# Attention and mixture-of-experts layer on one core: transposes set one by one among the matmuls of the attention steps with three and four key tiles, and the fourth flip set behind the output projection

## The chip, the cores and the metric

The kernel runs on one core of one Trainium2 chip. The time is the device time of one execution in microseconds (us), median of several executions. TensorE is called PE in the rows, and its weight loads PEld; VectorE is DVE, ScalarE ACT, GpSimd POOL, SyncE SP.

## The reference, cut to what matters

The input is 4 batches of 512 tokens with 256 numbers each. A layer norm is followed by attention with 16 query heads and 4 key/value heads of 128, causal inside each batch, then an output projection and the residual; a second layer norm is followed by 8 experts with top-2 routing and 2 shared experts. The change touches attention alone:

```python
q = rms_norm((x @ Wq).reshape(Bx, Sx, H, D), gq)
k = rms_norm((x @ Wk).reshape(Bx, Sx, KV, D), gk)
v = (x @ Wv).reshape(Bx, Sx, KV, D)
attn = jnp.einsum('bqhd,bkhd->bhqk', q, k) * scale     # k, v repeated for 4 heads each
attn = softmax(where(causal, attn, -inf))
out = jnp.einsum('bhqk,bkhd->bqhd', attn, v).reshape(Bx, Sx, H * D)
return out @ Wo
```

## The kernel before, in words

Attention comes first (about 602 us), then the experts. The tokens are 16 tiles of 128 (TILES), four for each batch (QT). A **step** s is one token tile t = s // 4 with one key/value head g = s % 4 and its group of four query heads (GROUP), so there are 64 steps, and 16 to a batch. A tile sees t % 4 + 1 key tiles (`keys_of`, line 63), so the scores of a head are 128, 256, 384 or 512 columns wide.

Every matmul is done three times (`product`, L1476): an operand is split in a high and a low part, and low x high, high x low and high x high are added in one PSUM bank. They are at L1478, L1479 and L1480, whatever they compute, so rows are told apart by tile names: scores<-kT,qT are the scores, shared<-w,xnT the projections, summed<-wo,oT the output projection, mixed<-pT,v the product of probabilities and values. Transposes are matmuls against an identity: shared<-ident,q_tok (L1491, tile QT), shared<-ident,kn (KT), shared<-ident,xn (XT), and flip<-ident,probs (L1565), a **flip**: it turns one key tile of the probabilities of four heads in four transposes. A projection ("Q", "K" or "V") is 6 matmuls of 512 columns, one of them for each pair of a row tile k and a part; an output projection of one step (`project_out`, L1494) is 12 matmuls of 256 columns; a mix of one key tile (`mix`, L1569) is 3 of 512.

TensorE's order is written by hand (L1643 to L1675). Step s makes the scores of step s and the flips and mixes of step m = s - 2 (LAG). It goes: scores of heads 0 and 1; `early` fills (QT of the next step; in the last step of a tile KT and QT of the next tile); the flips of key tiles 0 and 1; scores of heads 2 and 3; `middle` fills (one or two projections for later steps); the flips of key tiles 2 and 3; the output projection of the tile before; `late` fills (XT, in the first step of a tile); the mixes of all key tiles. In the last step of a tile (g = 3) the output projection comes ahead of the flips of tiles 2 and 3, and the projection behind them. In the last step of a batch ("wraps") all four scores come first.

The banks (PSUM): two `shared` in turn for the fills, two `scores` in turn for the heads, two `flip` in turn for the flips, one `mixed`, one `summed`. A bank is free again when its reader is done: a flip bank when VectorE has made the low half of the flip before last (semaphore s_pT), a scores bank when VectorE has taken the row maximum (s_max), a shared bank when ScalarE has copied tokens (s_tok) or VectorE has made the low half (s_low).

The other engines have orders of their own, which the diff doesn't touch. **ScalarE** in step s (L735 to L770): oT_hi of step m - 1 (L688), exp of heads 2 and 3 of step s - 1 (L677), the high halves of the early fills (L644, L649), of flips 0 and 1 (L683), exp of head 0, the copy of the first middle fill (L660 q_tok or k_tok, L642 for V), the high halves of flips 2 and 3, exp of head 1, the copy of the second middle fill, XT, squares (L669). **VectorE** (L1222 to L1265): row maximum of head 0 (L988), oT_lo (L906), row maximum of head 1, the bias of heads 0 and 1 (L1005), the low halves of the early fills and of flips 0 and 1 (L906), the inverse of the row sums (L1012), sums of squares (L997), row maxima of heads 2 and 3, their bias, V's low half, the low halves of flips 2 and 3, and the layer norms. **GpSimd** scales the probabilities of step s - 1 (L544), which are flipped in step s + 1.

A copy of a flip and its subtract stand in the code like this:

```python
def flip_high(s, j):                       # ScalarE, L680
    act.wait_ge(s_flip, t + 1)
    nc.scalar.activation(pT_hi[:, j, :], flip[t % 2][:, :], ACT.Copy).then_inc(s_pT_hi, 1)
def flip_low(s, j):                        # VectorE, L1014
    dve.wait_ge(s_pT_hi, t + 1)
    low(pT_lo[:, j, :], flip[t % 2][:, :], pT_hi[:, j, :], s_pT)
```

Of the kernel before, what the change touches and what calls it, by code (L numbers as in the profile page):

```python
# [26 lines left out]
def early(s):  # L27

    t, g = s // KV, s % KV
    if g < KV - 1:  # L30
        return [("QT", t, g + 1)]
    return [("KT", t + 1, 0), ("QT", t + 1, 0)] if t + 1 < TILES else []


def middle(s):

    t, g = s // KV, s % KV
    more = t + 1 < TILES
# [90 lines left out]
def build(nc, x, wq, wk, wv, wo, gq, gk, packed, wr, x2_dram, x2n_dram, slots_dram, out):  # L129

    ctx = ExitStack()
    with ctx:
# [1340 lines left out]

        @block.tensor
        def _(pe):
            def product(out_, a_hi, a_lo, b_hi, b_lo, first, last):  # L1476

                nc.tensor.matmul(out_, a_lo, b_hi, start=first, stop=False)  # L1478
                nc.tensor.matmul(out_, a_hi, b_lo, start=False, stop=False)  # L1479
                return nc.tensor.matmul(out_, a_hi, b_hi, start=False, stop=last)  # L1480

            def project(out_, t, c):
                for k in range(KT):
                    cols = slice(k * P, (k + 1) * P)
# [9 lines left out]
            def project_out(t, g):  # L1494

                pe.wait_ge(s_oT, t * KV + g + 1)
                if t == 0:
                    pe.wait_ge(s_wo_lo, g + 1)
                if t and g == 0:
                    pe.wait_ge(s_added_x, t)  # L1500
                for h in range(g * GROUP, (g + 1) * GROUP):
                    rows = slice(h * P, (h + 1) * P)
                    last = product(summed[:, 0:HID], oT_hi[:, rows], oT_lo[:, rows],
                                   wo_hi[:, h, :], wo_lo[:, h, :], h == 0, h == HEADS - 1)
                if g == KV - 1:
                    last.then_inc(s_summed, 1)

            def fill(f):

                kind, t, g = f  # L1510
                n = FILL_NO[f]
                to = shared[n % 2][:, :]
                if n >= 2:
                    user = FILLS[n - 2]
                    if user in TOK_NO:
                        pe.wait_ge(s_tok, TOK_NO[user] + 1)
                    else:
                        pe.wait_ge(s_low, TURNED_NO[user] + 1)
                if kind == "XT":
                    pe.wait_ge(s_xn, t + 1)  # L1520
                    last = turn(to, xn, KT)
                elif kind == "K":
                    pe.wait_ge(s_low, TURNED_NO["XT", t, 0] + 1)
                    if t == 0:
                        pe.wait_ge(s_w_lo, 2)
                    last = project(to, t, 0)
                elif kind == "V":
                    if t == 0:
                        pe.wait_ge(s_w_lo, 8)
                    last = project(to, t, KV * D)  # L1530
                elif kind == "Q":
                    if t == 0 and g < 2:
                        pe.wait_ge(s_w_lo, 4 + 2 * g)
                    elif t == 0:
                        pe.wait_ge(s_w_lo_too, 2 * g - 2)
                    last = project(to, t, KV_COLS + g * GW)
# [8 lines left out]
            def scores_of(s, h):  # L1545
# [9 lines left out]
                product(to, qT_hi[:, g % 2, cols], qT_lo[:, g % 2, cols], kT_hi[:, g, 0:keys_of(s) * P],  # L1555
                        kT_lo[:, g, 0:keys_of(s) * P], True, True).then_inc(s_scores, 1)

            def flip_tile(s, j):
                t = flips_before(s) + j
                if j == 0:  # L1560
                    pe.wait_ge(s_probs, (s + 1) * GROUP)
                if t >= 2:
                    pe.wait_ge(s_pT, t - 1)
                for h in range(GROUP):
                    last = nc.tensor.transpose(flip[t % 2][:, h * P:(h + 1) * P],  # L1565
                                               probs_of(s, h)[:, j * P:(j + 1) * P], ident[:, :])
                last.then_inc(s_flip, 1)

            def mix(s, j):  # L1569
# [7 lines left out]
                last = product(mixed[:, :], v_hi[:, j, cols], v_lo[:, j, cols],  # L1577
                               pT_hi[:, j, :], pT_lo[:, j, :], j == 0, j == i)
                if j == i:
                    last.then_inc(s_mixed, 1)  # L1580

# [61 lines left out]
            for s in range(ALL_STEPS):  # L1643
                m = s - LAG
                keys = keys_of(m) if m >= 0 else 0
                t, g = s // KV, s % KV
                scores_of(s, 0)
                scores_of(s, 1)
                wraps = g == KV - 1 and t % QT == QT - 1
                if wraps:  # L1650
                    scores_of(s, 2)
                    scores_of(s, 3)
                for f in early(s):
                    fill(f)
# [5 lines left out]
                if g < KV - 1:  # L1660
                    for f in middle(s):
                        fill(f)
                elif t:
                    project_out(t - 1, g)
                for j in range(2, keys):
                    flip_tile(m, j)
                if g == KV - 1:
                    for f in middle(s):
                        fill(f)
                elif t:  # L1670
# [175 lines left out]
```

## Time and profile before

| | |
|---|---|
| median of 3 runs | 1046.44 us (1046.4 to 1049.65) |
| profiled execution, its own time | 1046.63 us |
| its span, first to last instruction | 1044.8 us |
| PE busy | 1004.9 us (96%), 6990 matmuls |
| DVE, ACT, POOL busy | 750.9, 662.8, 400.0 us |
| granted clock of PE | 0.995 |

The 1.8 us between the span and the time lie outside the instructions. A row of the timeline has start, duration, engine, line, operation, output<-inputs, shapes and a count; idle time of the engine ahead of it and what ended it stand in brackets. Matmuls overlap: the duration of one is from its start to the modelled end of its data, so the cost of a matmul in a row of them is the distance of starts. Where equal instructions follow each other, one row stands for all of them.

### The profile page before, as it was taken

The numbers are of one execution on the slowest core, as the hardware profiler recorded it, in microseconds if no ns is written. First come the engines' busy times: TensorE is split into PE (matmuls) and PEld (weight loads), VectorE is DVE, ScalarE is ACT, GpSimd is POOL, SyncE is SP. The second block draws the span as 40 slices with busy tenths as digits, with TensorE's granted clock in tenths as the row PEclk, the third lists the DMA queues.
The fourth block names the chain that finished last, engine by engine and source line by source line (L and its number), as shares of the span: only waits on it lengthen the run. The fifth ranks groups of instructions, "written<-read, shape, count | busy, mean of one in ns | idle before, by whom it ended". The sixth has DMA issues, their size and how long they took to land.

```text
span 1044.8 us, 19588 instructions
## 1 busy us (share of the span) xinstructions
PE 1004.9 (96%) x6990; PEld 924.7 (89%) x6990; DVE 750.9 (72%) x2115; ACT 662.8 (63%) x1415; POOL 400.0 (38%) x484
## 2 busy tenths in 40 slices
PE   6899999999999999999999999999999999999995
PEld 5788878888879898888898799999999999999985
DVE  5787867787776787677877754438745788778895
ACT  5887667777766776677776743225334666666683
POOL 4555453445464445453555500000370222322232
PEclk9999999999999999999999999999999999999998
DMA  9500000000000000000000216565673232232221
GB/s 294 142 1 16 2 16 16 16 2 16 16 1 16 16 17 1 16 1 16 17 11 11 97 41 217 212 220 210 205 248 78 50 53 42 41 61 42 36 46 21
DMA packets 51376, 67.44 MB, mean 65 GB/s; under 512 B 9168, under 2 KB 47056, under 8 KB 50128
## 3 DMA queue, kind: packets, MB, share of 16 engines
q1 hardware_dynamic: 44128, 56.74, 17.0%
q0 software_dynamic: 7152, 9.46, 5.6%
q8 instruction: 56, 0.92, 0.4%
q14 instruction: 40, 0.33, 0.1%
HBM read 42.79 MB, written 23.40 MB: 63 GB/s over the span
## 4 chain that ended last, share of the span: by engine, by line
PE 71%; issue 10%; DVE 8%; POOL 5%; ACT 5%; DMA 1%; SPq 0%; POOLq 0%; DVEq 0%; ACTq 0%
PE scores L1478 6%; PE scores L1479 5%; PE scores L1480 5%; PE shared L1478 5%; PE shared L1480 5%; PE shared L1479 5%; PE flip L1565 5%; PE summed L1478 4%; PE summed L1479 4%; PE summed L1480 4%; PE mixed L1478 4%; PE mixed L1479 3%; PE mixed L1480 3%; PE flip L1478 3%; PE flip L1480 3%
## 5 line engine op out<-in xcount | busy, mean ns | idle before, releaser
L544 POOL TENSOR_TENSOR probs<-probs,rinv 128x256 f32<-128x256 f32 (+3 forms) x252 | 178.3, 738 | 174.0 <-DVE rinv L1012 174.0
L988 DVE CUSTOM_DVE_ANT_0 probs<-scores,mask 128x256 f32<-128x256 f32 (+3 forms) x252 | 118.9, 488 | 72.1 <-issue 72.1
L677 ACT ACTIVATE probs<-probs,nbias,rq 128x256 f32<-128x256 f32 (+3 forms) x252 | 163.9, 652 | 0.2 <-DVE nbias L1005 0.2
L612 POOL DMA_INDIRECT out<-y,meta x39 | 66.0, 1693 | 187.8 <-DVE y L1304 180.5
L521 POOL TENSOR_TENSOR rq<-ssq,power 128x4 f32<-128x4 f32 x80 | 82.4, 1030 | 94.0 <-DVE ssq L997 94.0
L906 DVE TENSOR_TENSOR pT_lo<-flip,pT_hi 128x512 fp32r<-128x512 f32 x160 | 103.7, 681 | 20.0 <-ACT pT_hi L683 19.9
L906 DVE TENSOR_TENSOR ew_lo<-resident,ew_hi 128x1024 fp32r<-128x1024 f32 (+3 forms) x114 | 112.8, 992 | 1.3 <-ACT ew_hi L691 1.0
L683 ACT ACTIVATE pT_hi<-flip 128x512 fp32r<-128x512 f32 x160 | 88.5, 595 | 22.3 <-PE flip L1565 21.9
L691 ACT ACTIVATE ew_hi<-resident 128x1024 fp32r (+6 forms) x114 | 97.7, 872 | 4.7 <-PE shared L1480 2.6
L1478 PE MATMUL scores<-kT_hi,qT_lo 128*128 128x128 f32 (+3 forms) x256 | 88.0, 344 | 8.0 <-DVE rowmax L988 7.2
L691 ACT ACTIVATE h_hi<-h 128x512 fp32r<-128x512 f32 (+1 forms) x96 | 53.6, 559 | 62.0 <-DVE h L1039 62.0
L1565 PE MATMUL flip<-ident,probs 128*128 128x128 f32 x636 | 86.7, 274 | 5.2 <-POOL probs L544 4.9
L1565 PEld LDWEIGHTS flip<-ident,probs 128*128 128x128 f32 x636 | 72.2, 141 | 12.6 <-POOL probs L544 6.2
L1480 PE MATMUL scores<-kT_hi,qT_hi 128*128 128x128 f32 (+3 forms) x256 | 82.7, 323 | 0.0
L1479 PE MATMUL scores<-kT_lo,qT_hi 128*128 128x128 f32 (+3 forms) x256 | 82.6, 323 | 0.0
L604 POOL DMA_INDIRECT slots_dram<-x_all,slot x32 | 31.2, 976 | 132.7 <-DVEq L1185 123.3
L1478 PE MATMUL shared<-w_hi,xnT_lo 128*128 128x512 f32 x192 | 77.9, 406 | 1.1 <-DVE w_lo L906 1.0
L906 DVE TENSOR_TENSOR h_lo<-h,h_hi 128x512 fp32r<-128x512 f32 (+1 forms) x96 | 57.7, 601 | 29.6 <-ACT h_hi L691 29.1
L1480 PE MATMUL shared<-w_hi,xnT_hi 128*128 128x512 f32 x192 | 76.3, 397 | 0.0
L1479 PE MATMUL shared<-w_lo,xnT_hi 128*128 128x512 f32 x192 | 76.2, 397 | 0.0
L1478 PE MATMUL summed<-wo_hi,oT_lo 128*128 128x256 f32 x256 | 74.7, 292 | 0.5 <-DVE oT_lo L906 0.5
L1478 PE MATMUL scores<-xT_hi,ew_lo 128*128 128x256 f32 x256 | 73.7, 288 | 0.3 <-issue 0.3
(248 smaller groups left out, 3311.1 us busy)
## 6 DMA issues: line engine op xcount, KB each, us to landing
resident<-experts SPq DMA_DIRECT2D x9, 1920.0 KB, 8.2
slots_dram<-rows_out SPq DMA_DIRECT2D x2, 2120.0 KB, 19.5
xb<-x2n_dram SPq DMA_DIRECT2D x16, 256.0 KB
out<-y SPq DMA_DIRECT2D x16, 256.0 KB
xb<-slots_dram SPq DMA_DIRECT2D x16, 256.0 KB
x_tok<-x SPq DMA_DIRECT2D x16, 128.0 KB, 2.2
probs<-Wq SPq DMA_DIRECT2D x8, 256.0 KB, 5.6
x_dram<-rows_out SPq DMA_DIRECT2D x16, 128.0 KB, 1.7
```

The source lines that it names most:

```text
L521: pool.tensor_tensor(rq[:, slot, :], ssq[:, slot, :], power[:, :], ALU.pow).then_inc(s_rms, 1)
L544: pool.tensor_tensor(row, row, scale, ALU.mult).then_inc(s_probs, 1)
L612: pool.indirect_dma_start(out=out, out_offset=bass.IndirectOffsetOnAxis(ap=meta[:, r, EXPERTS:META].bitcast(mybir.dt.int32), axis=0), in_= ...
L677: nc.scalar.activation(row, row, ACT.Exp, bias=nbias[:, u, h:h + 1], scale=rq[:, s % KV, h:h + 1], accum_out=rowsum[:, u, h:h + 1]).then_i ...
L683: nc.scalar.activation(pT_hi[:, j, :], flip[t % 2][:, :], ACT.Copy).then_inc(s_pT_hi, 1)
L691: nc.scalar.activation(out_, src, ACT.Copy).then_inc(s, 1)
L906: nc.vector.tensor_tensor(out_, src, f32(high_), ALU.subtract).then_inc(sem_, 1)
L988: nc.vector.tensor_tensor_reduce(out=probs_of(s, h), in0=scores[p % 2][:, 0:n_keys], in1=mask[:, SEQ - n_keys:SEQ], scale=1.0, scalar=-3.0 ...
L1478: nc.tensor.matmul(out_, a_lo, b_hi, start=first, stop=False)
L1479: nc.tensor.matmul(out_, a_hi, b_lo, start=False, stop=False)
L1480: return nc.tensor.matmul(out_, a_hi, b_hi, start=False, stop=last)
L1565: last = nc.tensor.transpose(flip[t % 2][:, h * P:(h + 1) * P], probs_of(s, h)[:, j * P:(j + 1) * P], ident[:, :])
```

## The change

`product` and `project` get a function `aside(i)` that they call between their matmuls, and the order uses it to put single transposes there:

- in steps of three and four key tiles (`wide`) that don't end a batch: the four transposes of the first early fill among the matmuls of head 1's scores (after each of its three, and a fourth), with the waits for the bank and the source ahead of the first;
- in the same steps: the flip of key tile 1 among the matmuls of head 2's scores, with head 3's scores behind;
- in every step whose m has three or more key tiles: the flip of key tile 2 inside the last `middle` projection, after its matmuls 2, 3, 4 and 5 (of 6). Where there is no projection, as a block;
- where m has four: the flip of key tile 3 inside mix 0, so behind the output projection;
- in the last step of a tile the output projection stays ahead of the projection.

No instruction is added or removed, and the programs of ScalarE, VectorE, GpSimd and SyncE stay as they are.

```diff
-            def product(out_, a_hi, a_lo, b_hi, b_lo, first, last):
+            def product(out_, a_hi, a_lo, b_hi, b_lo, first, last, aside=nothing, at=0):
                 nc.tensor.matmul(out_, a_lo, b_hi, start=first, stop=False)
+                aside(at)
                 nc.tensor.matmul(out_, a_hi, b_lo, start=False, stop=False)
+                aside(at + 1)
                 return nc.tensor.matmul(out_, a_hi, b_hi, start=False, stop=last)
-            def project(out_, t, c):
+            def project(out_, t, c, aside):
                 for k in range(KT):
...
-                                   w_hi[:, k, c:c + 512], w_lo[:, k, c:c + 512], k == 0, k == KT - 1)
+                                   w_hi[:, k, c:c + 512], w_lo[:, k, c:c + 512], k == 0, k == KT - 1, aside, 3 * k)
+                    if k < KT - 1:
+                        aside(3 * k + 2)
...
+            def flip_one(s, j, h):
+                t = flips_before(s) + j
+                if h:
+                    pass
+                elif j == 0:
+                    pe.wait_ge(s_probs, (s + 1) * GROUP)
+                if t >= 2 and h == 0:
+                    pe.wait_ge(s_pT, t - 1)
+                ins = nc.tensor.transpose(flip[t % 2][:, h * P:(h + 1) * P],
+                                          probs_of(s, h)[:, j * P:(j + 1) * P], ident[:, :])
+                if h == GROUP - 1:
+                    ins.then_inc(s_flip, 1)
...
+                wide = keys_of(s) >= 3
+                turns = early(s)
...
                 scores_of(s, 0)
-                scores_of(s, 1)
-                wraps = g == KV - 1 and t % QT == QT - 1
+                if wide and not wraps:
+                    scores_of(s, 1, turn_aside(turns[0], 0))
+                    turn_one(turns[0], 3)
+                    turns = turns[1:]
+                else:
+                    scores_of(s, 1)
...
-                for f in early(s):
+                for f in turns:
                     fill(f)
-                for j in range(min(keys, 2)):
+                between = keys >= 2 and wide and not wraps
+                for j in range(min(keys, 1 if between else 2)):
                     flip_tile(m, j)
-                if not wraps:
+                if between:
+                    scores_of(s, 2, flip_aside(1, 0))
+                    flip_one(m, 1, 3)
+                    scores_of(s, 3)
+                elif not wraps:
                     scores_of(s, 2)
                     scores_of(s, 3)
...
+                rest = middle(s)
+                if g == KV - 1 and t:
+                    project_out(t - 1, g)
+                for f in rest[:-1]:
+                    fill(f)
+                for f in rest[-1:]:
+                    if keys > 2:
+                        fill(f, flip_aside(2, -1))
+                    else:
                         fill(f)
...
+                if keys > 2 and not rest:
+                    flip_tile(m, 2)
+                if g < KV - 1 and t:
                     project_out(t - 1, g)
                 for f in late(s):
                     fill(f)
                 for j in range(keys):
-                    mix(m, j)
+                    if j == 0 and keys > 3:
+                        mix(m, j, flip_aside(3, 0))
+                        flip_one(m, 3, 2)
+                        flip_one(m, 3, 3)
+                    else:
+                        mix(m, j)
```

## Rows read from the trace of the kernel before

**Rows 1.** The page, part 1: busy time of the engines.
```profile
PE 1004.9 (96%) x6990; PEld 924.7 (89%) x6990; DVE 750.9 (72%) x2115; ACT 662.8 (63%) x1415; POOL 400.0 (38%) x484
```

**Rows 2.** Windows, third batch: span; PE, PEld, DVE, ACT, POOL busy; PE clock; DMA.
```profile
292.30:439.60 147.30, 143.93 (x898) 127.05 (x897) 110.88 (x392) 105.86 (x254) 72.07 (x97) 1.00 0.04 12
```

**Rows 3.** Waits of TensorE in the attention part: total, times, longest (us).
```profile
PE scores L1478 <- DVE rowmax L988: 7.2, 14, 2.1
PE mixed L1478 <- DVE pT_lo L906: 5.0, 9, 0.7
```

**Rows 4.** Timeline: transposes beside wide matmuls, steps 32 and 33.
```profile
311.42 0.38 PE L1491 MATMUL shared<-ident,xn 128*128 128x128 f32 x2
...
311.87 0.40 PE L1479 MATMUL mixed<-pT_lo,v_hi 128*128 128x512 f32 x1
...
319.54 0.39 PE L1480 MATMUL shared<-w_hi,xnT_hi 128*128 128x512 f32 x1
...
319.77 1.03 PE L1565 MATMUL flip<-ident,probs 128*128 128x128 f32 x8
...
320.76 0.28 PE L1479 MATMUL summed<-wo_lo,oT_hi 128*128 128x256 f32 x1
...
320.88 0.28 PE L1480 MATMUL summed<-wo_hi,oT_hi 128*128 128x256 f32 x1
```

**Rows 5.** Weight loads: timeline at 304 and 308.9 us, and the page.
```profile
303.95 0.19 PEld L1479 LDWEIGHTS mixed<-pT_lo,v_hi 128*128 128x128 f32 x1
...
304.18 0.40 PE L1479 MATMUL mixed<-pT_lo,v_hi 128*128 128x512 f32 x1
...
308.89 0.20 PEld L1565 LDWEIGHTS flip<-ident,probs 128*128 128x128 f32 x2 [0.50 <-DVE pT_lo L906]
...
L1565 PEld LDWEIGHTS flip<-ident,probs 128*128 128x128 f32 x636 | 72.2, 141 | 12.6 <-POOL probs L544 6.2
```

**Rows 6.** Timeline of step 31, from the output projection on.
```profile
298.28 0.28 PE L1480 MATMUL summed<-wo_hi,oT_hi 128*128 128x256 f32 x1
...
298.58 1.25 PE L1565 MATMUL flip<-ident,probs 128*128 128x128 f32 x8
...
299.59 0.48 PE L1478 MATMUL shared<-w_hi,xnT_lo 128*128 128x512 f32 x1
...
301.07 0.39 PE L1478 MATMUL mixed<-pT_hi,v_lo 128*128 128x512 f32 x1
...
301.27 0.60 ACT L660 ACTIVATE q_tok<-shared 128x512 f32<-128x512 f32 x1 [2.47 <-PE shared L1480]
...
301.75 0.39 PE L1478 MATMUL mixed<-pT_hi,v_lo 128*128 128x512 f32 x1
...
302.39 1.29 DVE L906 TENSOR_TENSOR pT_lo<-flip,pT_hi 128x512 fp32r<-128x512 f32 x2 [1.05 <-ACT pT_hi L683]
...
303.14 0.50 PE L1478 MATMUL mixed<-pT_hi,v_lo 128*128 128x512 f32 x1 [0.55 <-DVE pT_lo L906]
...
303.48 0.40 PE L1479 MATMUL mixed<-pT_lo,v_hi 128*128 128x512 f32 x1
```

**Rows 7.** Timeline of step 32: projection, subtract, flips, output projection.
```profile
307.73 0.40 PE L1480 MATMUL shared<-w_hi,xnT_hi 128*128 128x512 f32 x1
...
308.16 1.28 DVE L906 TENSOR_TENSOR pT_lo<-flip,pT_hi 128x512 fp32r<-128x512 f32 x2
...
308.89 1.26 PE L1565 MATMUL flip<-ident,probs 128*128 128x128 f32 x8
...
309.90 0.36 PE L1478 MATMUL summed<-wo_hi,oT_lo 128*128 128x256 f32 x1
```

**Rows 8.** Timeline of step 29: third flip, its copy, its subtract.
```profile
277.14 0.60 PE L1565 MATMUL flip<-ident,probs 128*128 128x128 f32 x4
...
277.78 0.60 ACT L683 ACTIVATE pT_hi<-flip 128x512 fp32r<-128x512 f32 x1 [1.21 <-PE flip L1565]
...
278.41 0.69 DVE L906 TENSOR_TENSOR pT_lo<-flip,pT_hi 128x512 fp32r<-128x512 f32 x1 [1.08 <-ACT pT_hi L683]
```

More of the change, by code:

```diff
@@ L1475, in _, with nothing @@
         def _(pe):
-            def product(out_, a_hi, a_lo, b_hi, b_lo, first, last):
+            def nothing(i):
+                pass
+            def product(out_, a_hi, a_lo, b_hi, b_lo, first, last, aside=nothing, at=0):
                 nc.tensor.matmul(out_, a_lo, b_hi, start=first, stop=False)
+                aside(at)
                 nc.tensor.matmul(out_, a_hi, b_lo, start=False, stop=False)
+                aside(at + 1)
                 return nc.tensor.matmul(out_, a_hi, b_hi, start=False, stop=last)
-            def project(out_, t, c):
+            def project(out_, t, c, aside):
                 for k in range(KT):
@@ L1506, in project_out, with bank_free @@
                     last.then_inc(s_summed, 1)
[L1508 to L1512, printed above, removed]
+            def bank_free(n):
                 if n >= 2:
@@ L1518, in fill, with turn_one @@
                         pe.wait_ge(s_low, TURNED_NO[user] + 1)
+            def turn_one(f, h):
+                kind, t, g = f
+                n = FILL_NO[f]
+                if h == 0:
+                    bank_free(n)
+                    if kind == "KT":
+                        pe.wait_ge(s_kn, t + 1)
+                    else:
+                        pe.wait_ge(s_tok, TOK_NO["Q", t, g] + 1)
+                src = kn[:, :] if kind == "KT" else q_tok[:, g % 2, :]
+                cols = slice(h * P, (h + 1) * P)
+                ins = nc.tensor.transpose(shared[n % 2][:, cols], src[:, cols], ident[:, :])
+                if h == GROUP - 1:
+                    ins.then_inc(s_fill, 1)
+            def fill(f, aside=nothing):
+                kind, t, g = f
+                n = FILL_NO[f]
+                to = shared[n % 2][:, :]
+                bank_free(n)
                 if kind == "XT":
@@ L1525, in fill @@
                         pe.wait_ge(s_w_lo, 2)
-                    last = project(to, t, 0)
+                    last = project(to, t, 0, aside)
                 elif kind == "V":
@@ L1529, in fill @@
                         pe.wait_ge(s_w_lo, 8)
-                    last = project(to, t, KV * D)
+                    last = project(to, t, KV * D, aside)
                 elif kind == "Q":
@@ L1535, in fill @@
                         pe.wait_ge(s_w_lo_too, 2 * g - 2)
-                    last = project(to, t, KV_COLS + g * GW)
+                    last = project(to, t, KV_COLS + g * GW, aside)
                 elif kind == "KT":
@@ L1543, in fill, with scores_of @@
                 last.then_inc(s_fill, 1)
-            def scores_of(s, h):
+            def scores_of(s, h, aside=nothing):
                 g, p = s % KV, s * GROUP + h
@@ L1555, in scores_of, with mix @@
                 product(to, qT_hi[:, g % 2, cols], qT_lo[:, g % 2, cols], kT_hi[:, g, 0:keys_of(s) * P],
-                        kT_lo[:, g, 0:keys_of(s) * P], True, True).then_inc(s_scores, 1)
-            def flip_tile(s, j):
[L1559 to L1563, printed above, removed]
+                        kT_lo[:, g, 0:keys_of(s) * P], True, True, aside).then_inc(s_scores, 1)
+                aside(2)
+            def flip_one(s, j, h):
+                t = flips_before(s) + j
+                if h:
+                    pass
+                elif j == 0:
[4 more added lines that the diff above has]
+                                          probs_of(s, h)[:, j * P:(j + 1) * P], ident[:, :])
+                if h == GROUP - 1:
+                    ins.then_inc(s_flip, 1)
+            def flip_tile(s, j):
                 for h in range(GROUP):
[L1565 to L1569, printed above, removed]
+                    flip_one(s, j, h)
+            def mix(s, j, aside=nothing):
                 i, g = s // KV % QT, s % KV
@@ L1577, in mix @@
                 last = product(mixed[:, :], v_hi[:, j, cols], v_lo[:, j, cols],
-                               pT_hi[:, j, :], pT_lo[:, j, :], j == 0, j == i)
+                               pT_hi[:, j, :], pT_lo[:, j, :], j == 0, j == i, aside)
                 if j == i:
@@ L1646, in _, with turn_aside, aside, flip_aside @@
                 t, g = s // KV, s % KV
-                scores_of(s, 0)
-                scores_of(s, 1)
-                wraps = g == KV - 1 and t % QT == QT - 1
+                wraps = g == KV - 1 and t % QT == QT - 1
+                wide = keys_of(s) >= 3
+                turns = early(s)
+                def turn_aside(f, at):
+                    def aside(i):
+                        if 0 <= i + at < GROUP:
+                            turn_one(f, i + at)
+                    return aside
+                def flip_aside(j, at):
+                    def aside(i):
+                        if 0 <= i + at < GROUP:
+                            flip_one(m, j, i + at)
+                    return aside
+                scores_of(s, 0)
+                if wide and not wraps:
[4 more added lines that the diff above has]
+                    scores_of(s, 1)
                 if wraps:
@@ L1652, in _ @@
                     scores_of(s, 3)
-                for f in early(s):
+                for f in turns:
                     fill(f)
-                for j in range(min(keys, 2)):
+                between = keys >= 2 and wide and not wraps
+                for j in range(min(keys, 1 if between else 2)):
                     flip_tile(m, j)
-                if not wraps:
+                if between:
[3 more added lines that the diff above has]
+                elif not wraps:
                     scores_of(s, 2)
                     scores_of(s, 3)
-                if g < KV - 1:
-                    for f in middle(s):
-                        fill(f)
[L1663 to L1670, printed above, removed]
+                rest = middle(s)
[7 more added lines that the diff above has]
+                    else:
+                        fill(f)
+                if keys > 2 and not rest:
+                    flip_tile(m, 2)
+                if g < KV - 1 and t:
                     project_out(t - 1, g)
```

1 line of the change is left out of this document (added).

## The prediction

> **What bounds the kernel now.** I read the page first: TensorE is busy for 96% of the span, VectorE for 72% [rows 1]. The attention part is four batches. Windows of 147.3 us put over the second, third and fourth hold the same work at the same places, so one can be studied for all (the third stands in [rows 2]; its granted clock is 1.00). The list of waits then gives what TensorE waits for in the whole attention part: 7.2 us for the row maxima that free a scores bank and 5.0 us for the low halves of the flipped probabilities lead it [rows 3]. That is little beside 592 us, so what an instruction costs while nothing waits comes first, and then each wait that the new order makes, moves or removes.
>
> Starts, not durations, tell the cost of a matmul, since they overlap. Three 512-wide ones take 0.68 us (301.07 to 301.75 is a whole product of mix 0), 0.228 each [rows 6]. From the last wide one at 319.54 over eight transposes to the second 256-wide one at 320.76 are 1.22 us; less 0.23 and one 0.12 leaves 0.87, so a transpose costs 0.109 [rows 4].
>
> **Does a transpose get cheaper between wide matmuls?** This is what one-to-one interleaving would have to give. I say no, from the weight loads. A load starts when the matmul before its own starts (at 303.95 for the one of 304.18), and only that one is ahead [rows 5]. So a wide matmul hides the load of the transpose behind it. But the next load, for a wide matmul, starts with the transpose, and such a load takes 0.11: after a wait, with nothing loaded ahead, the first mix matmul holds TensorE for 0.34 (303.14 to 303.48) where 0.23 is usual [rows 6]. A transpose in a row costs 0.109 already; between two wide ones it still has to cover 0.11 of loading. Nothing is left to gain. The seam itself can be read: two transposes and one 512-wide matmul, 311.42 to 311.87, take 0.45, against 2 x 0.109 + 0.228 = 0.446 [rows 4]. I take 5 ns for a seam, between 0 and the 10 ns that the rows resolve. The new order has 207 + 80 - 21 = 266 more places where a wide matmul follows a transpose (counted in the code; 252 transposes stand alone between two wide ones): **+1.3 us**. Its bounds are the rivals A and C below.
>
> **The pieces of the order, and their waits.** VectorE's and ScalarE's programs don't change, so each transpose that comes later makes them later, and each that comes earlier can meet a buffer that is not free.
>
> *QT or KT among head 1's scores, 28 steps:* no instruction is added; the scores are 0.2 us later, their maximum is taken behind the copy of the mixed bank, which is later anyway. Waits are reached one or two matmuls earlier; q_tok had been there for over 2 us. Zero; without that cover 0.2 us a step.
>
> *Second flip among head 2's scores, 28 steps:* it is complete 0.7 us later at 512 columns. Its copy is behind another copy on ScalarE, which takes up to 0.4 of this, and VectorE's subtract is behind two others, which take the rest but 0.1 to 0.2 us. Nobody on TensorE waits for tile 1 in these steps before the mix, over 3 us later. Zero.
>
> *Third flip inside the last projection.* Where a step has two projections, ScalarE's next copy is of the first one: nothing changes. Where it has one, that projection now ends 0.44 us later, and ScalarE takes its copy ahead of the flip's; in step 26 VectorE is later still, so it stays hidden. Two kinds of step are different.
>
> Steps 15, 31 and 47 (last of a batch, four keys; step 31 in [rows 6]). TensorE is done with the output projection at 298.40 (298.28 + 0.12), waits until 298.58 for the flip bank, makes eight transposes with another wait among them, then the projection from 299.59 to 301.07. ScalarE copies the projection at 301.27, then the two flips, VectorE subtracts at 302.39, and mix 2, due at 302.44, starts at 303.14. After the change the projection starts at 298.40, the bank is free when the third flip is reached, and with four transposes inside it ends at 298.40 + 6 x 0.228 + 0.44 = 300.21 instead of 301.07. All that hangs on it comes 0.86 earlier: mix 2 at 302.28, where TensorE arrives at 300.21 + 0.68 + 0.44 + 0.68 = 302.01 and still waits. The fourth flip's chain ends before mix 3. **-0.86 each, three times: -2.6 us.** Here the change pays.
>
> Steps 16, 32 and 48 (first of the next batch, narrow scores but four keys of the step behind; step 32 in [rows 7]). The third flip needs VectorE's subtract of the first one, which starts at 308.16 and frees the bank at 308.89. That time hangs on ScalarE's chain from the last mix and not on TensorE. Before, all six matmuls of the projection stood ahead of the wait, which was 0.24. Now only two do: TensorE arrives at 307.73, where the third one started, and stands for 1.16 us with four ready matmuls queued behind. It goes on at 308.89, and four transposes (0.44 and 0.06 for a load not made ahead) and four wide matmuls (0.91) end at 310.30. Before, the output projection began at 309.90, 0.08 more by its true start, with the fourth flip (0.44) ahead of it, so 309.54 is the time to compare. **+0.76 each, three times: +2.3 us.**
>
> *Fourth flip inside mix 0, behind the output projection.* Its wait (0.1 or 0.2 us in steps 31 and 32) goes and is counted above. But its products are due at mix 3, and now two mixes are the whole cover. From the start of its last transpose TensorE has 0.11 + 2 x 0.68 = 1.47 us of work. The chain, in step 29 where no engine is late: last transpose starts at 277.14 + 0.33 = 277.47, ScalarE at 277.78 (0.31), VectorE at 278.41 (0.63), its subtract takes 0.69, and TensorE follows about 0.05 later: 1.68 us [rows 8]. So it waits 0.21, and 0.11 more for a load not made ahead [rows 6]: **+0.32 us**. This holds in 14, 16, 17, 30, 32, 33, 46, 48 and 49: nine times, **+2.9 us**. In step 62 the old wait (0.2) goes against it: +0.1. In step 63 mix 2 is late already and nothing changes. ScalarE's exp of head 1, the q_tok copy and two squares queue behind the fourth flip in steps 17, 33 and 49; they end about when the mix does, 0 to 0.2 us late, and I add nothing.
>
> The expert part and its transfers start when attention is done and move with it.
>
> **The sum:** 1.3 - 2.6 + 2.3 + 2.9 + 0.1 = **+4.0 us**. The profiled execution took 1046.6 us and its sum is 1050.6; from the median shown, 1046.4, it is 1050.4. I give 1050.5.
>
> **The rivals.**
> A, faster: a transpose between two wide matmuls falls to what its own load needs. After a wait two such loads take 0.20 together, and one alone 0.14, so the second begins 0.06 behind the first [rows 5], so 0.05 could go from each of 252: -13.1 us, and with +2.7 of waits 1036.0. It decides from about 23 ns saved per transpose (5.8 us over 252). For it: in a row of transposes it cannot be seen whether load or stream sets the 0.109. Against it: the wide matmul's load needs 0.11 behind the transpose either way.
> The Trainium skill, TensorE: Matmul & The Clock Gate, section Step-by-step: what each phase is for, says that TensorE pulls weight loads ahead of matmuls in flight, so that the next tile's weights load while this one runs. By that rule with more than one load ahead the time would be that of rival A; the trace agrees with one ahead and shows no second.
> B, no difference that counts: seams cost nothing and the fourth flip's chain is 0.2 us shorter when ScalarE is idle, so that only +0.0 to +1.5 is left: 1047. For it: the 0.21 is the difference of two sums of four rows each. The bound below is also that the gain of steps 15, 31 and 47 stands alone with half the loss of 16, 32 and 48: 1045.
> C, much slower: every seam shows the transpose's load of 0.06, because a load of one kind does not go ahead beside a matmul of the other: 252 x 0.06 = +15, 1065. Against it: the seams in rows 4 show none of it.
> That the change does not do what it says can't be, as an order written by hand is what runs; only the alternation could be without effect, which is my forecast.
>
> **How the numbers follow.** A change below 0.3% (3.1 us) can't be told from none here. Chances: the forecast 0.50, A in any size that counts 0.16, B 0.28, C or a large part of it 0.06. Slower is the forecast and C, 0.56; same is B, 0.28; faster is A, 0.16. The range goes down to 1045, B's end, and up to 1055: seams at 10 ns (+1.3), the loss of steps 16, 32, 48 and the ScalarE queue in 17, 33, 49 half as large again (+1.7), and a second wait for mix 3 elsewhere (+1.5). A and half of C are left out.
>
> **What would show it.** In the timeline of step 32 a wait of about 1.2 us before the third flip, inside the projection. A wait of about 0.2 us before mix 3 in steps 30, 32 and 33, for VectorE's pT_lo. Step 31 shorter by 0.9 us, mix 2 still waiting a little. A transpose and the wide matmul behind it 0.34 us apart from the next transpose; a pair at 0.29 would be rival A and make the forecast wrong, one at 0.40 rival C. A batch of 148.2 to 148.8 us in place of 147.3.

## The result, and the profile after

The change makes the kernel slower, by about what was forecast: 1051.51 us median of 10 runs (1050.63 to 1052.6) against 1047.35 of 10 runs of the kernel before on the same chips. The ratio is 1.004 with a 95% interval of 1.0031 to 1.005, so +3.2 to +5.2 us. The forecast from the median of three runs then known (1046.44) was 1050.5, or +4.0; the measured medians are 4.2 apart.

The profiled execution took 1052.6 us, its span is 1050.8. It is the slowest of the ten, so its parts are compared with those of the profile before, not its sum with the median. The page, part 1, answers to [rows 1]:

```profile
PE 1007.8 (96%) x6990; PEld 917.9 (87%) x6990; DVE 754.3 (72%) x2115; ACT 666.1 (63%) x1415; POOL 400.0 (38%) x484
```

The same instructions, nearly the same shares. Averages do not show this change. The waits of TensorE in the attention part answer to [rows 3] (total, times, longest):

```profile
PE scores L1481 <- DVE rowmax L988: 6.6, 13, 2.1
...
PE mixed L1481 <- DVE pT_lo L906: 3.3, 6, 0.7
...
PE flip L1594 <- DVE pT_lo L906: 3.0, 3, 1.0
```

A new row is there: flips that wait for VectorE's low half, three times, 1.0 us each. The wait of the mixes for the same low half went from 5.0 us in 9 places to 3.3 in 6. This view leaves out a wait that ends while the matmul before is still being counted as busy, so it misses the waits of 0.2 us that matter here. What those cost is seen from the first scores of each step, in both traces. Attention takes 4.74 us more, from the first instruction to the end of the last step, and this is where (us more than before, by step; the first scores' starts are rows of the timeline at L1478 before and L1481 after):

```text
step                      batch 1   batch 2   batch 3   forecast
14, 30, 46                 +0.36     +0.38     +0.38      +0.32
15, 31, 47                 -0.82     -0.83     -0.80      -0.86
16, 32, 48                 +1.12     +1.12     +1.12      +1.08
17, 33, 49                 +0.37     +0.35     +0.35      +0.32
18, 34, 50                 +0.11     +0.12     +0.10      0 to 0.2
62                                   +0.18                +0.1
all other steps together             +1.13                +1.3 (all seams)
```

The +1.13 stands in the steps with three and four key tiles; the others cancel, a first step that is 0.41 longer among them (more on it below). A whole batch, from the first scores of step 32 to those of step 48, takes 148.69 us where it took 147.30; the prediction had 148.2 to 148.8.

The remaining 1.3 us of the span lie in the expert part, where nothing changed (450.7 us before, 452.0 in this execution); the spans of the ten executions reach from 1048.9 to this one's 1050.8.

The timeline of TensorE in step 32 answers to [rows 7]:

```profile
308.46 0.45 PE L1481 MATMUL shared<-w_hi,xnT_lo 128*128 128x512 f32 x1
308.75 0.40 PE L1483 MATMUL shared<-w_lo,xnT_hi 128*128 128x512 f32 x1
310.14 0.33 PE L1594 MATMUL flip<-ident,probs 128*128 128x128 f32 x1 [0.99 <-DVE pT_lo L906]
310.22 0.48 PE L1485 MATMUL shared<-w_hi,xnT_hi 128*128 128x512 f32 x1
310.54 0.27 PE L1594 MATMUL flip<-ident,probs 128*128 128x128 f32 x1
310.57 0.48 PE L1481 MATMUL shared<-w_hi,xnT_lo 128*128 128x512 f32 x1
310.88 0.27 PE L1594 MATMUL flip<-ident,probs 128*128 128x128 f32 x1
...
311.57 0.28 PE L1481 MATMUL summed<-wo_hi,oT_lo 128*128 128x256 f32 x1
```

The second matmul of the projection is worth 0.23 from its start at 308.75; TensorE could go on at 308.98 and goes on at 310.14, 1.16 us later. From transpose to transpose, with a wide matmul between, are 0.34 us (310.54 to 310.88): what the two cost in rows of their own, 0.109 and 0.228. Note how the trace shows a wide matmul behind a transpose: it starts 0.03 after it, and the next start is 0.31 later. Only the sum of both is a cost.

Step 30, the end of the mixes, with the fourth flip inside mix 0:

```profile
291.04 0.38 PE L1594 MATMUL flip<-ident,probs 128*128 128x128 f32 x2
...
292.41 0.40 PE L1485 MATMUL mixed<-pT_hi,v_hi 128*128 128x512 f32 x1
292.83 0.50 PE L1481 MATMUL mixed<-pT_hi,v_lo 128*128 128x512 f32 x1
293.17 0.40 PE L1483 MATMUL mixed<-pT_lo,v_hi 128*128 128x512 f32 x1
```

Mix 3 starts 0.42 after the last matmul of mix 2 instead of 0.23, and its own next start is 0.34 away instead of 0.23: 0.19 and 0.11. No bracket marks it, since the matmul before counts as busy for 0.40.

Step 31 is where the change pays, and answers to [rows 6]. It starts 2.07 us later than before (293.63 against 291.56), which is to be taken off:

```profile
300.48 0.39 PE L1481 MATMUL shared<-w_hi,xnT_lo 128*128 128x512 f32 x1
...
302.32 0.40 PE L1481 MATMUL mixed<-pT_hi,v_lo 128*128 128x512 f32 x1
...
302.52 0.60 ACT L660 ACTIVATE q_tok<-shared 128x512 f32<-128x512 f32 x1 [1.64 <-PE shared L1485]
...
303.64 1.35 DVE L906 TENSOR_TENSOR pT_lo<-flip,pT_hi 128x512 fp32r<-128x512 f32 x2 [0.22 <-ACT pT_hi L683]
...
304.39 0.50 PE L1481 MATMUL mixed<-pT_hi,v_lo 128*128 128x512 f32 x1
```

In the old frame the projection starts at 298.41, mix 0 at 300.25 and mix 2 at 302.32; the prediction had 298.40, 300.21 and 302.28.

### The profile page after: what moved, and what is told of

It is laid out like the page before. It is cut to its first block, busy times and chain, and to the rows that moved or that the text cites. A ratio compares the mean times of both kernels' runs of the same rounds, so it can differ in the third digit from the quotient of the medians.

```text
span 1050.8 us, 19588 instructions
## 1 busy us (share of the span) xinstructions
PE 1007.8 (96%) x6990; PEld 917.9 (87%) x6990; DVE 754.3 (72%) x2115; ACT 666.1 (63%) x1415; POOL 400.0 (38%) x484
## 4 chain that ended last, share of the span: by engine, by line
PE 76%; issue 7%; DVE 6%; POOL 5%; ACT 5%; DMA 2%; SPq 0%; POOLq 0%; DVEq 0%; ACTq 0%
PE scores L1481 6%; PE scores L1485 6%; PE scores L1483 6%; PE flip L1594 6%; PE shared L1481 5%; PE shared L1485 5%; PE shared L1483 5%; PE summed L1481 4%; PE summed L1483 4%; PE summed L1485 4%; PE mixed L1481 4%; PE mixed L1485 4%; PE mixed L1483 4%; PE flip L1481 3%; PE flip L1485 3%
## 5 line engine op out<-in xcount | busy, mean ns | idle before, releaser
L1594 PE MATMUL flip<-ident,probs 128*128 128x128 f32 x636 | 119.6, 273 | 7.9 <-POOL probs L544 4.9
L683 ACT ACTIVATE pT_hi<-flip 128x512 fp32r<-128x512 f32 x160 | 92.0, 596 | 41.8 <-PE flip L1594 41.6
L1481 PE MATMUL scores<-kT_hi,qT_lo 128*128 128x128 f32 (+3 forms) x256 | 90.7, 354 | 7.4 <-DVE rowmax L988 6.6
L1594 PEld LDWEIGHTS flip<-ident,probs 128*128 128x128 f32 x636 | 79.9, 140 | 15.8 <-DVE pT_lo L906 6.4
L1485 PE MATMUL scores<-kT_hi,qT_hi 128*128 128x128 f32 (+3 forms) x256 | 87.8, 343 | 0.0
L1483 PE MATMUL scores<-kT_lo,qT_hi 128*128 128x128 f32 (+3 forms) x256 | 87.7, 343 | 0.0
L1481 PE MATMUL shared<-w_hi,xnT_lo 128*128 128x512 f32 x192 | 79.1, 412 | 1.9 <-DVE w_lo L906 1.8
L1485 PE MATMUL shared<-w_hi,xnT_hi 128*128 128x512 f32 x192 | 80.7, 420 | 0.0
L1481 PE MATMUL scores<-xT_hi,ew_lo 128*128 128x256 f32 x256 | 73.7, 288 | 0.3 <-issue 0.3
L1481 PE MATMUL summed<-wo_hi,oT_lo 128*128 128x256 f32 x256 | 72.9, 285 | 0.5 <-DVE oT_lo L906 0.5
```

Of the source, the lines that this page charges most:

```text
L1594: ins = nc.tensor.transpose(flip[t % 2][:, h * P:(h + 1) * P], probs_of(s, h)[:, j * P:(j + 1) * P], ident[:, :])
```

## The experiments

Times are medians, with the kernel before measured on the same chip; the interval in microseconds is the ratio's, times 1047. "Attention" is the shift of its end in the one traced execution. Two places vary by themselves from execution to execution, and in both the trace shows the granted clock of TensorE. In step 7 TensorE waits 1.9 us for GpSimd in every trace; in e4 and e6 the clock is at half (1.2 in place of 2.4 GHz) for some microseconds behind that wait, and the step takes 1.54 and 1.59 us more. A window over that place, in the kernel before and in e4 (span; PE, PEld, DVE, ACT, POOL busy; PE clock; DMA):

```profile
69.40:72.60 3.20, 3.20 (x28) 3.11 (x27) 2.36 (x5) 1.66 (x4) 0.49 (x1) 1.00 0.03 8
...
69.40:72.60 3.20, 3.20 (x17) 3.20 (x16) 2.53 (x5) 1.77 (x4) 0.32 (x1) 0.50 0.03 8
```

28 matmuls begin or run there at 1.00 and 17 at 0.50. The other place is the first step. From 20 to 27 us the granted clock is 0.76 in the traces of the kernel before, e4, e5, e6 and e8, and 0.51 to 0.53 in those of the change, e1, e2, e3, e7 and e9, whose first step is 0.4 us longer. Up to there the edits change nothing but, in e8, VectorE's order, and what decides it stays open. Shifts are therefore also given without these places.

### e1: the alternation among the scores alone

```diff
 (the change; middle fills, flips 2 and 3, and mixes as before)
-                rest = middle(s)
...
+                if g < KV - 1:
+                    for f in middle(s):
+                        fill(f)
```

> Only the transposes among the scores (28 steps; 168 more places where a wide matmul follows a transpose, 84 per kind of aside); third and fourth flips stay as before. Theory (the order costs seams and waits, transposes get no cheaper): seams at 3 to 5 ns, +0.5 to +0.8 us on 1047, no new wait of TensorE; a transpose and the wide matmul behind it 0.34 us apart from the next transpose. Rival A (a transpose between wide matmuls is cheaper by 0.05): -5 to -6 us. Rival C (each seam shows a weight load of 0.06): +10 us.

1048.28 against 1047.37; ratio 1.0006 (0.9997 to 1.0015), so -0.3 to +1.6 us. Attention +0.64, +0.1 of it in step 62 and the rest spread over all wide steps. The count in the expectation is wrong: a wide step has 6 places where a wide matmul follows a transpose and had 1, so 140 are new, not 168; 0.5 us over 140 is 3 to 4 ns for each. No new row is in the list of waits. Step 62 has a longer one that the list leaves out: its fourth flip starts 4.97 us into the step where it started at 4.85, since the second flip is complete later and its subtract frees the bank. The timeline in step 28:

```profile
260.69 0.27 PE L1536 MATMUL shared<-ident,q_tok 128*128 128x128 f32 x1
260.72 0.48 PE L1485 MATMUL scores<-kT_hi,qT_hi 128*128 128x512 f32 x1
261.04 0.38 PE L1536 MATMUL shared<-ident,q_tok 128*128 128x128 f32 x2
```

0.35 from transpose to transpose. Rival A wanted 0.29 and -5 us, rival C 0.40 and +10. Both are out: the alternation gives nothing and costs next to nothing.

### e2: the third flip back behind the projection in steps 16, 32 and 48

```diff
-                    if keys > 2:
+                    if keys > 2 and s % STEPS:
                         fill(f, flip_aside(2, -1))
...
-                if keys > 2 and not rest:
+                if keys > 2 and (not rest or s % STEPS == 0):
                     flip_tile(m, 2)
```

> The change, but in steps 16, 32 and 48 the third flip is a block behind the projection, as before. Theory: the wait of about 1.2 us inside the projection goes back to about 0.24 behind it, 0.76 to 0.8 us a step less, so 2.3 us less than the change: +1.9 to +2.4 us on the kernel before. Rival (the loss is spread over the seams and not in this wait): as the change, +4 us.

1049.46 against 1047.37; ratio 1.0018 (1.0009 to 1.0027), +0.9 to +2.8 us. Attention +2.14 where the change has +4.74. The row of flips that wait for pT_lo is gone from the list; steps 16, 32 and 48 go from +1.12 to +0.19, +0.17 and +0.17. That is 0.94 a step, more than the 0.76 forecast for the wait, and it is what four wide matmuls (0.91) and their seams take that stand ahead of the wait again. The wait itself ends at the same time in all orders: the third flip starts 4.24 or 4.25 us into step 32 in the kernel before, in the change, in e2 and in e3.

### e3: the fourth flip back ahead of the output projection

```diff
+                if g < KV - 1 and keys > 3:
+                    flip_tile(m, 3)
                 if g < KV - 1 and t:
                     project_out(t - 1, g)
...
-                    if j == 0 and keys > 3:
+                    if j == 0 and keys > 3 and g == KV - 1:
```

> The change, but the fourth flip stands as a block ahead of the output projection wherever the step is not the last of its tile (steps 14, 16, 17, 30, 32, 33, 46, 48, 49, 62). Theory: the wait before mix 3 goes, 0.32 us in nine steps and 0.1 in one, and with it the ScalarE queue of about 0.1 us in steps 18, 34, 50: 3.0 to 3.3 us less than the change, +0.9 to +1.4 us on the kernel before. Rival (mix 3 is not what costs there): +4 us.

1049.06 against 1047.37; ratio 1.0011 (1.0002 to 1.002), +0.2 to +2.1 us. Attention +1.78. What the change loses in steps 14, 17, 18, 30, 33, 34, 46, 49 and 50 is gone (each below 0.1 now); steps 16, 32 and 48 are left with +0.80. The wait inside the projection is still there, with the same row as in the change (flip <- DVE pT_lo, 3.0 us, 3 times). The traces have it 2.96 us below the change, where 3.0 to 3.3 were expected; the median, +1.7, lies a little above the +0.9 to +1.4.

So in these steps the late third flip alone costs 0.80, the late fourth alone 0.18 (e2), and both 1.12, 0.14 more than the two. The kernel before has a wait that either edit alone removes, and that can be saved only once: its fourth flip waits for its bank. In step 32 it starts at 309.49, 0.21 behind the transpose before it (at 309.28) where 0.109 is usual, and 0.06 go to a load not made ahead, 0.16 together:

```profile
309.49 0.33 PE L1565 MATMUL flip<-ident,probs 128*128 128x128 f32 x1
```

In e2 the fourth flip stands in mix 0, this wait is gone, and mix 3 pays for it as in the change, 0.43 behind the last matmul of mix 2 and 0.33 to its own next start, 0.31 more than without a wait:

```profile
313.93 0.39 PE L1485 MATMUL mixed<-pT_hi,v_hi 128*128 128x512 f32 x1
314.36 0.50 PE L1481 MATMUL mixed<-pT_hi,v_lo 128*128 128x512 f32 x1
314.69 0.40 PE L1483 MATMUL mixed<-pT_lo,v_hi 128*128 128x512 f32 x1
```

0.31 less 0.16 is 0.15, near the 0.18 seen. In e3 the wait is gone too, since the third flip is later. The prediction had counted this wait inside its 0.76 (it took 309.54, with the wait in it, as the time to compare), so 0.76 and 0.32 are to be held against 0.80 and 0.32, and both fit.

### e4: only the last step of a batch changed

```diff
-                wide = keys_of(s) >= 3
+                wide = False
...
+                if wraps:
+                    rest = middle(s)
...
+                else:
+                    if g < KV - 1:
+                        for f in middle(s):
+                            fill(f)
...
```

Under `wraps` stands the new order of the middle fill, flips 2 and 3 and the mixes, under `else` the old one.

> The kernel before, changed only in the last step of each batch (third flip inside the projection behind the output projection, fourth inside mix 0). Theory: mix 2 starts 0.86 us earlier in steps 15, 31 and 47, nothing in 63: -2.4 to -2.7 us, 1044.8 on 1047.35. Rival (the time gained is lost again in the next step, whose third flip waits for ScalarE's chain): 0.

1045.17 against 1047.37; ratio 0.9973 (0.9962 to 0.9985), -4.0 to -1.6 us. Steps 15, 31 and 47 are 0.83, 0.83 and 0.84 shorter, and the next steps are as long as before, so nothing is given back. The mixes' wait for pT_lo is 3.4 us in 6 places against 5.0 in 9. It is faster than the kernel before, by about 0.3%. Attention is 1.12 us shorter in the trace, with the 1.54 of step 7 in it.

### e9: the change without the two parts that cost

The edits of e2 and e3 together.

> The change with both parts undone that were found to cost: the third flip behind the projection in steps 16, 32 and 48, and the fourth flip ahead of the output projection except in the last step of a tile. What is left of the change is the alternation and the last step of a batch. Theory (the parts add): +0.6 for the seams and -2.5 for the last steps, so -1.9 us, 1045.5 on 1047.4. Rival (the parts depend on each other and their costs move elsewhere): between 0 and +1 us.

1046.27 against 1047.13; ratio 0.9987 (0.9978 to 0.9996), -2.3 to -0.4 us. Attention -1.39, or -1.1 without the start: -2.51 in steps 15, 31 and 47, and seams in the wide steps (up to 0.08 each). No other step is longer by 0.1 but step 62 (+0.11, as in e1). The parts add, with the seams nearer +1.4 than the +0.6 that I took over from e1 alone; the flips inside the projections have seams too.

### e5: why mix 2 waited at all

In the last step of a tile TensorE makes flips 2 and 3 ahead of the projection, but ScalarE copies the projection first, and VectorE gets the flips late [rows 6]. Here TensorE is left alone and ScalarE follows its order:

```diff
+                if s % KV == KV - 1:
+                    for j in range(2, keys):
+                        flip_high(m, j)
                 for f in rest[:1]:
...
-                for j in range(2, keys):
-                    flip_high(m, j)
+                if s % KV < KV - 1:
+                    for j in range(2, keys):
+                        flip_high(m, j)
```

> The kernel before, TensorE's order untouched; in the last step of a tile (g = 3) ScalarE copies the flips of tiles 2 and 3 ahead of the projection, in the order in which TensorE makes them there. Theory (mix 2 waits in steps 11, 15, 27, 31, 43, 47 and 59 only because ScalarE takes the projection's copy first): seven waits of 0.81 us go, so -5.7 us, 1041.7 on 1047.4; q_tok's copy comes up to 1.1 us later, before anyone needs it. Rival (VectorE is late there too, or q_tok is missed in the next step): -2 us or less.

1041.43 against 1047.40; ratio 0.9944 (0.993 to 0.9957), -7.3 to -4.5 us. Steps 11, 27, 43, 59 are 0.81 to 0.84 shorter and 15, 31, 47 0.84 to 0.86, 5.84 together. No later step differs by more than 0.06 (attention is 6.66 shorter, 0.8 of it in the start and the first step, which vary). The timeline of step 31 (which starts 3.3 us earlier than in the kernel before):

```profile
295.97 1.20 ACT L683 ACTIVATE pT_hi<-flip 128x512 fp32r<-128x512 f32 x2 [0.48 <-PE flip L1569]
...
297.75 0.39 PE L1482 MATMUL mixed<-pT_hi,v_lo 128*128 128x512 f32 x1
297.95 0.60 ACT L660 ACTIVATE q_tok<-shared 128x512 f32<-128x512 f32 x1 [0.79 <-PE shared L1484]
297.95 1.28 DVE L910 TENSOR_TENSOR pT_lo<-flip,pT_hi 128x512 fp32r<-128x512 f32 x2
...
299.12 0.39 PE L1482 MATMUL mixed<-pT_hi,v_lo 128*128 128x512 f32 x1
```

Mix 2 follows mix 0 at 1.37, two mixes of 0.68 and no wait, where it had 2.07 [rows 6]. VectorE's subtract now starts with q_tok's copy and not 1.1 behind it. So the one gain of the change was a repair on TensorE's side of something that ScalarE's order causes, and it reached only three of the seven places.

### e6 and e7: transposes among narrow matmuls

The kernel before, with the same kind of alternation in steps of one key tile (128 columns), from step 16 on; e7 has e5's edit as well.

```diff
+                if narrow:
+                    scores_of(s, 1, turn_aside(turns[0], 0))
+                    turn_one(turns[0], 3)
...
+                    for j in range(2):
+                        if j < keys:
+                            scores_of(s, 2 + j, flip_aside(j, 0))
+                            flip_one(m, j, 3)
```

> The kernel before; in the steps of one key tile from step 16 on (12 steps) the transposes of QT or KT stand among head 1's scores and flips 0 and 1 among those of heads 2 and 3, where a matmul has 128 columns. Theory: a transpose's weight load takes 0.06 and one of the high and low parts 0.11, so a 128-wide matmul (0.05 of data) in front of a transpose costs 0.06 instead of 0.11: 0.05 for each of 5 to 8 new places a step, where TensorE is the bound. Steps 16, 32, 48 are bound by ScalarE's chain at their third flip and gain nothing; the others 0.1 to 0.4 each: -1 to -3 us. Rival (seams cost here as among the wide ones, and nothing is saved): +0.3 us.

> Both of the above. Theory: the sum, -6.7 to -8.7 us, about 1039.7. Rival (ScalarE's chain becomes the bound): -5.7 us, as the copy order alone.

e6: 1047.11 against 1047.40, ratio 0.9994 (0.9985 to 1.0003). e7: 1041.77 against 1047.40, ratio 0.9941 (0.9927 to 0.9955). No difference that can be told from none, and e7 is e5. In the traces steps 19, 35 and 51 are 0.12 shorter, and no other of the twelve moves by more than 0.06; together they are 0.5 us shorter, where 1 to 3 were expected. The timeline of e6 in step 33:

```profile
316.52 0.30 PE L1536 MATMUL shared<-ident,q_tok 128*128 128x128 f32 x1
316.57 0.31 PE L1483 MATMUL scores<-kT_lo,qT_hi 128*128 128x128 f32 x1
316.72 0.30 PE L1536 MATMUL shared<-ident,q_tok 128*128 128x128 f32 x1
...
317.62 0.40 PE L1594 MATMUL flip<-ident,probs 128*128 128x128 f32 x2
317.92 0.33 PE L1481 MATMUL scores<-kT_hi,qT_lo 128*128 128x128 f32 x1
```

A transpose and a 128-wide matmul take 0.20 together, against 0.109 + 0.111 in rows of their own: the pair saves 0.02, half of what I expected. And head 3's scores are seen at 317.92, 0.30 behind the first of two transposes, where 0.14 is usual (0.109 and the 0.03 at which a matmul is seen behind a transpose). What holds them was not tried; the row maximum that frees their bank is the only wait that the code has there.

### e8: the rest of the waits

e5 with one more exchange, on VectorE:

```diff
+                early_max = keys_of(s) <= 2 or s % STEPS == STEPS - 1
+                if early_max:
+                    row_max(s, 1)
                 if m >= 1:
                     mixed_low(m - 1)
-                row_max(s, 1)
+                if not early_max:
+                    row_max(s, 1)
```

> The copy order of e5, and on VectorE the row maximum of head 1 ahead of oT_lo in steps of one and two key tiles and in the last step of a batch. Theory: head 3's scores wait there for a bank whose maximum is held up by oT_lo, which waits for ScalarE (0.88 us in steps 20, 36, 52, 0.59 in 21, 37, 53, 0.53 in 15, 31, 47, 63); these waits shrink or go, -4 to -6 us more than e5, about 1036.5. Rival (oT_lo comes later and the chain of ScalarE and VectorE behind it decides): as e5, 1041.5.

1036.80 against 1047.13; ratio 0.9899 (0.9884 to 0.9914), -12.1 to -9.0 us (four runs): faster than the kernel before by about 1%, and 4.4 us more of a gain than e5 has, within the 4 to 6 expected. Its steps 15, 31 and 47 are 1.36, 1.36 and 1.35 shorter, 20, 36 and 52 0.63, 21, 37 and 53 0.58, 0.59 and 0.56, and 63 0.50. Its waits of TensorE:

```profile
PE flip L1573 <- POOL probs L544: 4.9, 5, 1.9
PE scores L1486 <- DVE rowmax L992: 2.3, 2, 2.1
...
PE mixed L1486 <- DVE pT_lo L910: 1.3, 2, 0.7
```

The row maxima, first in [rows 3] with 7.2 us in 14 places, are down to 2.3 in 2.

## Why the prediction was right, point by point

**A transpose between wide matmuls gets no cheaper.** Right, and shown: e1 and 0.34 to 0.35 us for the pair. The reason given, that the next weight load starts with the transpose and needs 0.11, fits and is not proved by it; any other floor of 0.11 would show the same. The loads can be seen to do what it says, in the change's step 31:

```profile
301.29 0.27 PE L1594 MATMUL flip<-ident,probs 128*128 128x128 f32 x1
301.29 0.19 PEld L1481 LDWEIGHTS shared<-w_hi,xnT_lo 128*128 128x128 f32 x1
301.31 0.48 PE L1481 MATMUL shared<-w_hi,xnT_lo 128*128 128x512 f32 x1
301.42 0.14 PEld L1594 LDWEIGHTS flip<-ident,probs 128*128 128x128 f32 x1
...
301.63 0.27 PE L1594 MATMUL flip<-ident,probs 128*128 128x128 f32 x1
```

The load for the wide matmul starts with the transpose ahead of it, at 301.29, and not before. e6 speaks for more than one floor: in front of a transpose, whose own load is short, a narrow matmul got cheaper by 0.02 and not by 0.05. The Trainium skill's rule of loads pulled ahead (TensorE: Matmul & The Clock Gate, section Step-by-step: what each phase is for) says nothing of how many; by the trace it is one. With a second the time would by rival A's sum have been 5 to 6 us less in e1, which none of its runs shows.

**Seams at 5 ns, +1.3 us.** Right in size. Over all pairs of a transpose and a wide matmul in the trace of the change, transpose to transpose is 0.345 us at 512 columns and 0.288 at 384, against 0.109 + 0.229 and 0.109 + 0.175 in rows of their own: 7 and 4 ns. e1, whose places are mostly at 384 columns, has 3 to 4 ns, and the steps of the change that nothing else touches have 1.13 us together.

**Steps 15, 31, 47: -0.86.** Measured -0.82, -0.83 and -0.80, alone (e4) -0.83 or -0.84. The difference is the seams in the step.

**Steps 16, 32, 48: +0.76 for the third flip.** Measured 0.80 alone (e3). The mechanism is the one described: the flip bank is freed at a time that the order of TensorE does not move (4.24 or 4.25 us into the step in four traces), TensorE arrives with two matmuls done instead of six, and four ready ones stand behind the wait.

**The fourth flip: +0.32 in nine steps.** Measured 0.35 to 0.38 in the six that have no wait inside the projection, of which e3 leaves 0.03 to 0.05, so 0.32 to 0.34. In the other three the change has 0.32 on top of e3's 0.80. The 0.18 of e2 is the same cost less the bank wait of the kernel before, which the prediction had counted in the other term. Step 62 +0.18 for +0.1, some 0.04 of it seams.

**Nothing for ScalarE's queue in 17, 33, 49.** Mis-sized: 0.10 to 0.12 in each step behind them, 0.33 together. Exp, copy and squares stand behind the fourth flip there and push the copy of the mixed bank: oT_hi starts 0.31 us into step 34, with ScalarE busy up to it, where it started at 0.20 after an idle stretch of 1.53 us. With the flip ahead again (e3) this goes too. It had been bounded at 0 to 0.2 a step and left out of the sum.

**No cost for QT, KT and the second flip.** Right for the change: no step from 20 to 29 is longer by more than 0.08. That nobody on TensorE waits for what the second flip holds up is not so everywhere: where the fourth flip keeps its old place, it waits 0.12 longer in step 62 (e1, also e3 and e9, +0.11 to +0.13 for the step). The change escapes it, as its fourth flip is later.

**The sum.** 1.13 - 2.45 + 3.36 + 2.19 + 0.18 + 0.33 = 4.74 us in the traces, against 1.3 - 2.6 + 2.3 + 2.9 + 0.1 = 4.0 (of the forecast 2.9, three times 0.32 belong to the steps of the 3.36). Each term but the queue was near; the 0.33 of the queue is the part left out. Rival A's 252 x 0.05 is 12.6 and not 13.1, which changes nothing in its case.

Rival B's idea, that the fourth flip's chain might fit, is out by the wait of 0.19 before mix 3 in step 30 and by e3. What was not seen beforehand is what e5 shows: that the wait whose removal makes the change's one gain could be had whole from ScalarE's order. It stood in [rows 6], q_tok's copy at 301.27 behind flips that were done at 299.83.

## What to carry to other kernels

Putting transposes between wide matmuls saved nothing here: the pair cost what its parts cost in rows of their own, and a few nanoseconds more. So ask first what each costs in a row, and what would have to overlap for the pair to cost less. An alternation can still pay where it takes work out of the way of a wait, as in the last step of a batch. Each piece moved forward in a queue meets its wait earlier with all later work behind it, and each moved backward takes cover from its reader: go through both for every step shape, not for the commonest. And where an engine waits for a chain of two others, compare the order in which they take the work with the order in which it is made, before changing the engine that waits.

## What the runs showed of the hardware that had not been expected

After a wait, a matmul with 512 columns holds TensorE for 0.34 instead of 0.23 us, and a transpose less: in step 32 of the kernel before the first transpose behind the wait starts at 308.89 and the second at 309.06, 0.17 where 0.109 is usual. So the exposed load is 0.11 for one and 0.06 for the other. In rows of their own both kinds of 128-wide matmul cost 0.11 nevertheless, and alternating 0.10 each. A transpose is seen 0.03 us ahead of the wide matmul behind it in the trace, which would read as a free transpose to one who takes single distances.

After the same wait of 1.9 us in step 7 the granted clock of TensorE stayed at 1.00 in nine traces and was 0.50 between 69.4 and 72.6 us in e4, and likewise in e6, with 1.5 to 1.6 us lost. A single trace of a run can hold such a stretch or not, so a shift of that size has to be looked for step by step before it is put down to an edit.
